# Attention projections of a decoder layer: one fp32 matmul each in place of three fp16 matmuls on split operands

## The diff under test

The weights of the projections stay in fp32 as they are loaded, in the space that held their two parts. The input is loaded in fp32 straight into the two buffers that held its halves, and the latents are kept as one fp32 tile each. Every projection is one fp32 matmul per chunk instead of three fp16 matmuls. The units that made the parts (`ph`, `pl`, `xt`, `xl`) leave the orders of units; all others keep their order. The load of a batch's input now waits until the projections of the batch two before it are done, and no longer for the split of the one before it. The scale of 64 that the weight parts carried is gone.

```
-        wp = sb("wp", [P, 2 * W_ALL], F16)
-        wph, wpl = wp[:, 0:W_ALL], wp[:, W_ALL:2 * W_ALL]
+        wp = sb("wp", [P, W_ALL])
...
-        xTh, xTl = [[a[:, i * T:(i + 1) * T].bitcast(F16).rearrange("p (c t) -> p c t", c=DC) for a in xT] for i in range(2)]
-        qch, qcl = sb("qch", [P, T], F16), sb("qcl", [P, T], F16)
+        xTc = [a[:, :].rearrange("p (c t) -> p c t", c=DC) for a in xT]
+        qc = sb("qc", [P, T])
...
                 if u == "load_x":
-                    if b:
-                        sp.wait_ge(a_xT, b)
-                        sp.wait_ge(p_xT, b)
-                    sp.dma_start(x_sb[:, :, :], x_cols[:, :, b * T:(b + 1) * T]).then_inc(x_ld, 16)
+                    if b >= 2:
+                        sp.wait_ge(pe_qkv, b - 1)
+                        sp.wait_ge(pe_qk, (b - 1) * 4)
+                    sp.dma_start(xTc[b % 2], x_cols[:, :, b * T:(b + 1) * T]).then_inc(x_ld[b % 2], 16)
...
-                elif u == "x_low":
-                    pool.wait_ge(a_xT, b + 1)
-                    nc.gpsimd.tensor_tensor(xTl[b % 2], x_sb[:, :, :], xTh[b % 2], ALU.subtract).then_inc(p_xT, 1)
...
-                    nc.vector.scalar_tensor_tensor(qcl[:, :], ps_q[:, 128:128 + T], 1.0 / W_SCALE, qch[:, :], ALU.mult,
-                                                   ALU.subtract).then_inc(v_qc, 1)
...
-                    nc.vector.tensor_scalar(kvh[:, :], ps_kvT[0:KVR, 0:T], g_sb[:, 0:1], None, ALU.mult).then_inc(v_kvh, 1)
-                    dve.wait_ge(v_kvh, b + 1)
-                    nc.vector.scalar_tensor_tensor(kvl[:, :], ps_kvT[0:KVR, 0:T], g_sb[:, 0:1], kvh[:, :], ALU.mult,
-                                                   ALU.subtract).then_inc(v_kvT, 1)
+                    nc.vector.tensor_scalar(kvT[:, :], ps_kvT[0:KVR, 0:T], g_sb[:, 0:1], None, ALU.mult).then_inc(v_kvT, 1)
...
                     for t in range(TT):
-                        rows = slice(t * P, (t + 1) * P)
                         for c in range(DC):
-                            three(ps_kv[:, t * KVR:(t + 1) * KVR], (x_h[:, c, rows], x_l[:, c, rows]),
-                                  w_part(W_KV + c * KVR, KVR), c == 0, c == DC - 1)
+                            mm(ps_kv[:, t * KVR:(t + 1) * KVR], x_b[:, c, t * P:(t + 1) * P], w_part(W_KV + c * KVR, KVR),
+                               start=(c == 0), stop=(c == DC - 1), skip_group_check=True)
...
-                    once(pw_lo, 2)
-                    pe.wait_ge(v_qc, b + 1)
+                    loaded_once(1)
+                    pe.wait_ge(a_qc, b + 1)
                     s = ps_qk[k % 2]
-                    three(s[:, 0:T], w_part(W_QR + k * P, P), (qch[:, :], qcl[:, :]))
+                    mm(s[:, 0:T], w_part(W_QR + k * P, P), qc[:, :], start=True, stop=True)
                     for c in range(DC):
-                        last = three(s[:, T:2 * T], w_part(W_KR + c * H * RD + k * P, P),
-                                     (xTh[b % 2][:, c, :], xTl[b % 2][:, c, :]), c == 0, c == DC - 1)
+                        last = mm(s[:, T:2 * T], w_part(W_KR + c * H * RD + k * P, P), xTc[b % 2][:, c, :], start=(c == 0), stop=(c == DC - 1))
...
-                    three(s[:, 0:T], w_part(W_QC + k * P, P), (qch[:, :], qcl[:, :]))
-                    three(s[:, T:2 * T], w_part(W_KC + k * P, P, KVR), (kvh[:, :], kvl[:, :])).then_inc(pe_ct, 1)
+                    mm(s[:, 0:T], w_part(W_QC + k * P, P), qc[:, :], start=True, stop=True)
+                    mm(s[:, T:2 * T], w_part(W_KC + k * P, P, KVR), kvT[:, :], start=True, stop=True).then_inc(pe_ct, 1)
```

More of the change, by code:

```diff
@@ L123 @@
 SCALAR_ORDER = """
[L124 to L143, removed]
+sq.0 qc.0 wh0.0 wh1.0 mk.0 ca0.0 ca1.0 wh2.0 ct0.0 ct1.0 sq.1 qc.1 mc0.0 mc1.0 mc2.0 cx.0 ca2.0 mc3.0 mc4.0 ca3.0
@@ new lines @@
+mc5.0 mc6.0 mc7.0 wh3.0 va.0 ca0.1 ca1.1 ct0.1 vc.0 sq.2 qc.2 wh0.1 ct1.1 se0.0 se1.0 se2.0 ca2.1 ca3.1 se3.0 se4.0
+wh1.1 sv0.0 se5.0 se6.0 se7.0 sv1.0 sv2.0 wh2.1 sv3.0 ca0.2 ca1.2 ca2.2 sb.0 va.1 ca3.2 sq.3 ct0.2 qc.3 se0.1 se1.1
+ss.0 ct1.2 se2.1 se3.1 st0.0 st1.0 wh3.1 st2.0 se4.1 st3.0 se5.1 sv0.1 wh0.2 se6.1 se7.1 sv1.1 sv2.1 sv3.1 ca0.3 ca1.3
+cx.1 wh1.2 sb.1 va.2 wh2.2 ce0.0 ce1.0 ce2.0 ce3.0 ct0.3 cv0.0 ce4.0 sq.4 ss.1 qc.4 ce5.0 ce6.0 cv1.0 cv2.0 ce7.0
+ca2.3 st0.1 st1.1 cv3.0 ca3.3 wh3.2 st2.1 st3.1 se0.2 se1.2 se2.2 vc.1 sv0.2 se3.2 cb.0 ct1.3 cx.2 sv1.2 se4.2 wh0.3
@@ new lines @@
+se5.2 se6.2 se7.2 ca0.4 sv2.2 ce0.1 sv3.2 ce1.1 ce2.1 ce3.1 ca1.4 sb.2 va.3 ce4.1 cv0.1 x2.0 ce5.1 ss.2 ct0.4 sq.5
+ce6.1 qc.5 ce7.1 cv1.1 st0.2 cv2.1 st1.2 wh1.3 wh2.3 ca2.4 vc.2 cv3.1 se0.3 se1.3 se2.3 se3.3 ct1.4 st2.2 st3.2 ca3.4
+cb.1 se4.3 sv0.3 sv1.3 se5.3 se6.3 se7.3 sv2.3 ce0.2 cx.3 sv3.3 ce1.2 ce2.2 sb.3 x2.1 cv0.2 ca0.5 ca1.5 wh3.3 va.4
+ce3.2 sq.6 ce4.2 ce5.2 cv1.2 ce6.2 ce7.2 qc.6 ss.3 ct0.5 ct1.5 se0.4 se1.4 cv2.2 st0.3 st1.3 cv3.2 ca2.5 st2.3 sv0.4
+se2.4 ca3.5 se3.4 se4.4 se5.4 st3.3 cb.2 sv1.4 sv2.4 ca0.6 ca1.6 vc.3 se6.4 se7.4 ce0.3 ce1.3 sv3.4 cv0.3 cx.4 ca2.6
@@ new lines @@
+ce2.3 sb.4 va.5 x2.2 sq.7 ce3.3 ce4.3 ct0.6 ce5.3 ss.4 qc.7 ce6.3 cv1.3 st0.4 st1.4 st2.4 ce7.3 ca3.6 cv2.3 cv3.3
+st3.4 se0.5 se1.5 se2.5 vc.4 se3.5 sv0.5 se4.5 cb.3 ct1.6 sv1.5 ca0.7 ca1.7 se5.5 se6.5 se7.5 sv2.5 ce0.4 sv3.5 cx.5
+ca2.7 ce1.4 ce2.4 sb.5 ce3.4 ca3.7 ce4.4 ce5.4 cv0.4 ce6.4 ss.5 x2.3 ce7.4 va.6 cv1.4 st0.5 st1.5 st2.5 cv2.4 cv3.4
+ct0.7 vc.5 ct1.7 se0.6 se1.6 se2.6 se3.6 sv0.6 st3.5 cb.4 wh0.4 wh1.4 sv1.6 se4.6 se5.6 se6.6 se7.6 sv2.6 ce0.5 sv3.6
+ce1.5 va.7 cx.6 sb.6 ce2.5 ce3.5 cv0.5 ce4.5 ce5.5 cv1.5 ce6.5 ss.6 ce7.5 cv2.5 x2.4 st0.6 st1.6 st2.6 wh2.4 vc.6
@@ L144 @@
+se0.7 cv3.5 se1.7 wh3.4 se2.7 st3.6 cb.5 se3.7 sv0.7 wh0.5 wh1.5 se4.7 se5.7 sv1.7 se6.7 se7.7 sv2.7 wh2.5 sv3.7 wh3.5
+cx.7 sb.7 ce0.6 ce1.6 wh0.6 ce2.6 gx.4 cv0.6 ce3.6 ce4.6 ce5.6 ss.7 cv1.6 ce6.6 ce7.6 st0.7 cv2.6 st1.7 cv3.6 wh1.6
+x2.5 st2.7 st3.7 vc.7 gw0.4 wh2.6 gw1.4 cb.6 gw2.4 ce0.7 ce1.7 ce2.7 ce3.7 cv0.7 ce4.7 ce5.7 wh3.6 ce6.7 ce7.7 cv1.7
+gw3.4 cv2.7 cv3.7 wh0.7 wh1.7 cb.7 x2.6 gw4.4 wh2.7 wh3.7 x2.7 fh.4
 """
 VECTOR_ORDER = """
-pl0.0 pl1.0 kv.0 la.0 wl0.0 ro0.0 ro1.0 ro2.0 kt.0 pl2.0 ro3.0 wl1.0 ct0.0 ct1.0 kv.1 wl2.0 la.1 kt.1 ro0.1 ro1.1
@@ L147 @@
[L147 to L161, removed]
@@ L162 @@
-wl2.6 cs.6 lg.5 wl3.6 gh3.4 ge.4 co.7 gS2.4 wl0.7 gh4.4 wl1.7 gS3.4 cw.7 gS4.4 cl.7 gR.4 cs.7 lg.6 wl2.7 wl3.7 lg.7
-fl.4
+kv.0 la.0 wl0.0 ro0.0 ro1.0 ro2.0 kt.0 ro3.0 wl1.0 ct0.0 ct1.0 kv.1 wl2.0 la.1 kt.1 ro0.1 ro1.1 ro2.1 ro3.1 sm0.0
+sm1.0 sm2.0 sm3.0 sm4.0 sm5.0 sm6.0 sm7.0 sn.0 kv.2 sc.0 ct0.1 la.2 wl3.0 wl0.1 ct1.1 ro0.2 ro1.2 sm0.1 ro2.2 sm1.1
+sm2.1 wl1.1 ro3.2 sm3.1 sm4.1 kt.2 so.0 sm5.1 sm6.1 sm7.1 sn.1 sw.0 sc.1 sl.0 kv.3 ct0.2 ss.0 la.3 wl2.1 ct1.2 ro0.3
+ro1.3 cm0.0 cm1.0 wl3.1 ro2.3 cm2.0 cm3.0 sm0.2 wl0.2 cm4.0 cm5.0 cm6.0 cm7.0 so.1 sm1.2 cn.0 sm2.2 cc.0 ro3.3 sm3.2
@@ new lines @@
+kt.3 sw.1 sl.1 sm4.2 ss.1 sm5.2 kv.4 sm6.2 la.4 wl1.2 ct0.3 sm7.2 sn.2 ro0.4 ro1.4 cm0.1 cm1.1 sc.2 wl2.2 wl3.2 co.0
+ro2.4 cm2.1 cm3.1 cm4.1 cm5.1 ct1.3 cm6.1 cw.0 cm7.1 ro3.4 cn.1 cl.0 cc.1 sm0.3 cs.0 sm1.3 so.2 kt.4 wl0.3 sm2.3 sw.2
+sl.2 sm3.3 ss.2 sm4.3 sm5.3 lg.0 sm6.3 ct0.4 kv.5 sm7.3 la.5 sn.3 sc.3 cm0.2 cm1.2 cm2.2 cm3.2 wl1.3 ro0.5 ro1.5 ro2.5
+ct1.4 co.1 cm4.2 sm0.4 cm5.2 cm6.2 cm7.2 cn.2 cw.1 cc.2 kt.5 sm1.4 cl.1 sm2.4 ro3.5 cs.1 so.3 sm3.4 sm4.4 sm5.4 sm6.4
+sw.3 sm7.4 wl2.3 sn.4 lg.1 sl.3 ss.3 kv.6 sc.4 la.6 ct0.5 wl3.3 ct1.5 ro0.6 cm0.3 cm1.3 cm2.3 cm3.3 ro1.6 ro2.6 sm0.5
@@ new lines @@
+co.2 cm4.3 cm5.3 cm6.3 cm7.3 cn.3 cc.3 ro3.6 cw.2 kt.6 cl.2 sm1.5 sm2.5 so.4 sm3.5 cs.2 sm4.5 sm5.5 kv.7 sw.4 sl.4
+lg.2 ss.4 sm6.5 ct0.6 sm7.5 la.7 sn.5 ro0.7 ro1.7 ro2.7 sc.5 cm0.4 cm1.4 co.3 cm2.4 cm3.4 ro3.7 cm4.4 cm5.4 cm6.4
+cm7.4 ct1.6 cw.3 cn.4 cl.3 cc.4 sm0.6 sm1.6 sm2.6 so.5 kt.7 cs.3 sw.5 sl.5 sm3.6 ss.5 sm4.6 sm5.6 sm6.6 sm7.6 sn.6
+sc.6 lg.3 cm0.5 cm1.5 cm2.5 ct0.7 ct1.7 cm3.5 co.4 cm4.5 cm5.5 cm6.5 cm7.5 wl0.4 cn.5 cw.4 cl.4 cc.5 sm0.7 sm1.7 sm2.7
+so.6 sm3.7 wl1.4 sw.6 cs.4 sl.6 sm4.7 ss.6 sm5.7 sm6.7 sm7.7 sn.7 sc.7 cm0.6 cm1.6 wl2.4 cm2.6 co.5 wl3.4 cm3.6 cm4.6
@@ L164 @@
+cm5.6 wl0.5 cw.5 cl.5 wl1.5 cs.5 cm6.6 cm7.6 cn.6 cc.6 wl2.5 so.7 wl3.5 sw.7 lg.4 sl.7 g1.4 wl0.6 ss.7 g2.4 g3.4 cm0.7
+cm1.7 cm2.7 co.6 gh0.4 cm3.7 cm4.7 cm5.7 gh1.4 gS0.4 cm6.7 cm7.7 gh2.4 cn.7 cc.7 wl1.6 cw.6 gS1.4 cl.6 wl2.6 cs.6 lg.5
+wl3.6 gh3.4 ge.4 co.7 gS2.4 wl0.7 gh4.4 wl1.7 gS3.4 cw.7 gS4.4 cl.7 gR.4 cs.7 lg.6 wl2.7 wl3.7 lg.7 fl.4
 """
 GPSIMD_ORDER = """
-xl.0 lr.0 xl.1 ro0.0 ad0.0 ro1.0 ad1.0 lo0.0 ro2.0 ro3.0 lo1.0 lr.1 ad2.0 lo2.0 ad3.0 lo3.0 xl.2 cx.0 ro0.1 ro1.1
-ad0.1 ro2.1 ro3.1 ad1.1 lr.2 lo0.1 xl.3 ad2.1 ad3.1 lo1.1 lo2.1 lo3.1 ro0.2 ro1.2 ad0.2 ro2.2 ad1.2 ad2.2 ro3.2 ad3.2
@@ L168 @@
[L168 to L172, removed]
@@ L173 @@
-ke.6 sr.7 cx.7 ss.7 cr.6 ke.7 cr.7 gg.4
+lr.0 ro0.0 ad0.0 ro1.0 ad1.0 lo0.0 ro2.0 ro3.0 lo1.0 lr.1 ad2.0 lo2.0 ad3.0 lo3.0 cx.0 ro0.1 ro1.1 ad0.1 ro2.1 ro3.1
+ad1.1 lr.2 lo0.1 ad2.1 ad3.1 lo1.1 lo2.1 lo3.1 ro0.2 ro1.2 ad0.2 ro2.2 ad1.2 ad2.2 ro3.2 ad3.2 sr.0 lr.3 lo0.2 ss.0
```

(105 more changed lines are left out.)

## What the kernel has to compute

```
kv_c = x @ W_kv                                # 256 -> 64
kv_c = kv_c * rsqrt(mean(kv_c * kv_c) + EPS) * g_kv
q_c = x @ W_q                                  # 256 -> 128
k_content = heads(kv_c @ W_kdec, 16);  v = heads(kv_c @ W_vdec, 16)
q_content = heads(q_c @ W_qdec, 16)            # 16 heads of 16
k_rope = heads(x @ W_krope, 32);  q_rope = heads(q_c @ W_qrope, 32)   # 16 heads of 32
...  # rotation, softmax(q k^T) v, output projection, cross-attention, experts
```

## Where the time went without the edit

| what | before |
|---|---|
| median of 3 runs | 670.7 us |
| the profiled execution, its span | 664.9 us |
| TensorE (PE) busy | 586.4 us, 88% |
| VectorE (DVE) busy | 515.6 us, 78% |
| ScalarE (ACT) busy | 408.3 us, 61% |
| GpSimd (POOL) busy | 296.5 us, 45% |
| chain that ended last | PE 62%, issue 13%, DVE 12%, POOL 6%, ACT 4%, DMA 2% |

### Its profile

The page is one execution under the profiler, slowest core; times in us unless marked ns, Lnnn a source line. Parts: engine busy times, 40 slices in busy tenths (PEclk is TensorE's granted clock), DMA queues, the critical chain, the costliest instruction groups (busy, mean ns, idle before and its releaser), DMA issues.

```text
span 664.9 us, 21311 instructions
## 1 busy us (share of the span) xinstructions
PE 586.4 (88%) x7553; PEld 432.8 (65%) x7553; DVE 515.6 (78%) x1101; ACT 408.3 (61%) x879; POOL 296.5 (45%) x247
## 2 busy tenths in 40 slices
PE   2669989999999999999997687789999999999990
PEld 1347656676766676666564455668888888888860
DVE  5887999997986887787787878688866766666665
ACT  4435767877678676777887686366544444444454
POOL 3889567542464655410212010335354444444434
PEclk9899999999999999999999799799999999999996
DMA  9445261352233222305354023322233333333535
GB/s 285 143 107 144 74 204 43 106 137 63 70 93 105 65 57 49 81 6 165 105 168 136 1 77 115 128 36 41 41 57 50 50 50 50 50 49 50 128 73 142
DMA packets 39921, 59.76 MB, mean 90 GB/s; under 512 B 6832, under 2 KB 27568, under 8 KB 39696
## 3 DMA queue, kind: packets, MB, share of 16 engines
q1 hardware_dynamic: 31952, 47.66, 24.0%
q0 software_dynamic: 7488, 10.23, 9.5%
q10 hardware_dynamic: 384, 0.52, 0.3%
HBM read 34.15 MB, written 11.67 MB: 69 GB/s over the span
## 4 chain that ended last, share of the span: by engine, by line
PE 62%; issue 13%; DVE 12%; POOL 6%; ACT 4%; DMA 2%; SPq 0%; ACTq 0%; DVEq 0%; POOLq 0%
PE bank L1810 10%; PE bank L1812 5%; PE bank L1400 4%; PE bank L1426 3%; PE scores L1800 3%; PE scores L1802 3%; PE scores L1457 3%; PE scores L1801 3%; DVE mxc L1174 3%; PE bank L1379 3%; PE bank L1800 2%; PE bank L1802 2%; PE bank L1801 2%; DVE mx L1139 2%; PE bank L1380 2%
## 5 line engine op out<-in xcount | busy, mean ns | idle before, releaser
L797 ACT ACTIVATE probs<-scores 128x768 f32<-128x768 f32 (+1 forms) x128 | 114.6, 917 | 47.4 <-PE scores L1433 30.6
L660 POOL DMA_INDIRECT acc_rows<-x,slot_row x39 | 64.3, 1649 | 106.7 <-DVE x L1306 95.7
L1810 PE MATMUL bank<-w_sb,wp 128*128 x312 | 109.7, 379 | 1.3 <-DVE wp L1293 1.3
L1174 DVE TENSOR_REDUCE mxc<-scores 128x4 f32<-128x1024 f32 x64 | 76.2, 1219 | 15.0 <-PE scores L1473 14.4
L1812 PE MATMUL bank<-w_sb,wp 128*128 x312 | 85.1, 273 | 0.0
L868 ACT ACTIVATE probs<-scores,b_sb 128x128 f32<-128x128 f32 x160 | 45.6, 368 | 55.9 <-PE scores L1802 55.9
L868 ACT ACTIVATE probs<-bank,b_sb 128x128 f32<-128x128 f32 x152 | 43.3, 368 | 51.5 <-PE bank L1802 51.5
L1291 DVE CAST wp<-probs 128x512 f16<-128x512 f32 x78 | 34.2, 439 | 49.3 <-ACT probs L868 49.2
L594 POOL TENSOR_TENSOR rstd<-rstd,minus_half 128x2 f32<-128x2 f32 x16 | 14.1, 879 | 121.8 <-DVE rstd L950 121.8
L1139 DVE TENSOR_REDUCE mx<-scores 128x6 f32<-128x768 f32 x64 | 59.6, 951 | 7.8 <-PE scores L1433 7.3
L1800 PE MATMUL scores<-xT,w_sb 128*128 128x128 f16 x320 | 60.2, 222 | 3.3 <-DVE xT L988 3.3
(11 more groups left out here) (288 smaller groups left out, 1699.0 us busy)
## 6 DMA issues: line engine op xcount, KB each, us to landing
w_sb<-w_sb SPq DMA_DIRECT2D x184, 64.0 KB, 2.2
wstage<-in_w_exp SPq DMA_DIRECT2D x16, 512.0 KB, 3.8
w_sb<-in_w_exp SPq DMA_DIRECT2D x8, 512.0 KB, 5.0
wp<-in_w_exp SPq DMA_DIRECT2D x8, 512.0 KB, 3.4
x_sb<-in_x_by_feature SPq DMA_DIRECT2D x8, 256.0 KB, 3.8
ctx_raw<-in_ctx SPq DMA_DIRECT2D x8, 256.0 KB, 3.0
x_res<-in_x SPq DMA_DIRECT2D x8, 256.0 KB, 3.3
x_rows<-x SPq DMA_DIRECT2D x8, 256.0 KB, 2.4
```

Source lines behind the costliest of these rows:

```text
L660: nc.gpsimd.indirect_dma_start(out=acc_rows[:, :], out_offset=bass.IndirectOffsetOnAxis(ap=slot_row[:, n:n + 1], axis=0), in_=yb[n % 2], i ...
L797: nc.scalar.activation(probs[:, 2 * (k % 4):2 * (k % 4) + 2, 0:cols], ps_p[pair[u, k, b]][:, :, 0:cols], ACT.Exp, scale=(SELF_SCALE, CROSS ...
L1174: nc.vector.tensor_reduce(mxc[:, 2 * k:2 * k + 2, :], ps_p[pair[u, k, b]][:, :, :].rearrange("p h (a k) -> p h a k", a=2), axis=AX.X, op=A ...
L1810: mm(o[:, 0:2 * D], ah[:, u, f, :], weights(e, at, 2 * D), start=(f == 0), stop=(f == FC - 1), skip_group_check=True)
```

## Expected

TensorE was taken as the bound from about 60 us to the end of the attention, GpSimd before that. 670.7 us plus 19 for fp32 matmuls minus 6 for splits gave about 684; predicted 683 us, range 672 to 692.

## Timing with the edit

New time over old: 1.0424, so slower.

The changed kernel takes 700.17 us (median of 4 runs, 698.48 to 701.44) against 671.42 us before: 1.0424 times as long, 95% interval 1.037 to 1.0478. It is slower, as forecast, but by 29 us where 12 were forecast, and outside the range of 672 to 692 us. The two profiled spans differ by more, 699.4 against 664.9 us, since the profiled execution before lies at the short end of its runs (666.0 to 673.3 us).

The account below looks back on a forecast made before the run.

Parts of the forecast that it names:

- the fp32 matmuls (+19 us): Projections on TensorE: fp32 matmuls cost 3 us a batch, about 19 us over the six and a half batches without slack.
- the splits (-6 us): Start of the kernel: removing the input's split and later splits from the saturated GpSimd stretch gives back 6 us.
- One fp32 matmul at 0.45 us against three fp16 ones at 0.33 us: Projections of 256 columns on TensorE: each trade costs 0.125 us more, 2.5 us for the 20 triples of a batch.
- The 0.5 us that were added for the latents of a batch: Four latent triples of 64 columns on TensorE: fp32 weight loads hide badly, losing perhaps 0.5 us more a batch.
- six and a half batches: Batches after the first one and a half, where TensorE has slack: these pay the fp32 matmuls, about 19 us.
- the sum of 684 us: Whole kernel: 670.7 + 19 - 6, about 684 us; the time predicted was 683 us.

## Review

### Why the direction was right and the size wrong

**The main cause of the surplus was not in the sum at all: a wait that the change moved.** The changed kernel took 29 us more than before, where 12 were forecast. The forecast added the fp32 matmuls (+19 us) and took off the splits (-6 us), and never priced the new condition of the input load. With the input going straight into the two buffers that the matmuls read, its load has to wait until the rope projections of the batch two before it are done; before, it waited for the split of the batch before it, and that split needed only the rope projections of the batch three before the load's. So the load of batch 5 was issued at 91.73 us before and at 109.18 us after. The loads go out in the written order of one queue, so whatever stands behind the input waits too: pieces of expert weights, and the moves of the heads. ScalarE also works through its list in order and stands at the split of those weights, and TensorE then waits for a copy that ScalarE holds behind it. Two runs show the price from both sides. With a third input buffer, so that a load waits for the batch three before it again and the orders stay, the changed kernel goes from 700.2 to 687.1 us. With the wait alone put into the kernel before, fp16 matmuls and all, that goes from 671.1 to 684.5 us. So 13.1 to 13.4 of the 29 us are this wait, a term that the sum had at nothing.

**It struck more than once, early in the pipeline.** The latents of batch 2 start at 44.09 us after the change and at 41.27 us with the third buffer; the stretch from there to the output projection of batch 0 takes 36.9 against 33.7 us; that from the output projection of batch 0 to that of batch 1 takes 35.5 against 31.0 us. The sum, 10.4 us, is there by 116 us. Before the third buffer was tried, 7 to 11 us were expected from it, counted from two stops of ScalarE alone (3.54 and 6.40 us), and so that too came out short.

**One fp32 matmul at 0.45 us against three fp16 ones at 0.33 us: right.** The 0.5 us that were added for the latents of a batch, as an estimate, measured 0.58 us (0.94 us after, 0.36 before). In the stage between the output projections of batches 1 and 6, 86 matmuls of 256 columns and 4 groups of latents run; at 0.127 and 0.58 us more for each that is 10.9 + 2.3 = 13.2 us. To see this price without the moved wait, take the changed kernel with a third input buffer and with ScalarE's function table loaded at the head of its program, which took 684.2 us. There the stage takes 226.5 us (from 103.92 to 330.42); before, 214.25 us (from 103.88 to 318.13): 12.3 us more. TensorE fills it in both (idle for 6.4 of 226 us and for 7.0 of 214 us), so the time goes into the end. When one of the three matmuls of each rope projection was left out of that kernel, 5.9 of the 7.3 us of matmul time left out came back in the stage. The Trainium skill, "FP8 and Floating Point Precision", section "TensorE Precision Notes", says that true fp32 takes four passes through the array; the trace agrees, 0.454 us for an fp32 matmul against 0.109 us for an fp16 one, about 4.2 times.

**6 us given back at the start by the removed splits: wrong, but so was the count of batches that pay.** In the kernel with the third buffer and the early table the latents of batch 2 start at 39.14 us against 40.78 us before, so the start gave 1.6 us, not 6. The removed low part of `q_c` brought the first rope projection nearer to the latents of batch 0 (1.1 us behind them and no longer 2.7), but these latents in fp32 take 3.8 us on the path where the fp16 ones took 2.1, and so they take back most of it. In both kernels the records of this first stretch last about twice as long as later (2.02 us for two fp32 matmuls of 256 columns, later 1.08), although the row of 8 to 12 us lists a granted clock of 1.00; why is not shown. The first input also landed later in this trace (8.89 against 7.44 us, from a load issued at 2.70 us in both; the kernel before with the late load, whose first loads are the same, has 8.67 us); with that set aside the start gave about 3 us, an estimate. On the other side not six and a half batches paid the fp32 matmuls in full but those of the stage from 104 us on, 4.3 batches by its 86 matmuls at 20 a batch; at 104 us that kernel stood level with before (103.92 against 103.88 us). The two errors cancel, which is luck: the sum of 684 us is what the kernel measures with the moved wait and the table load out of the way, 684.2 us.

**A second small thing was moved, not removed.** ScalarE's function table had been loaded while the weights came in, ahead of their split. With the splits gone, its first activation is one that waits for TensorE, and the load of 1.28 us fell behind it, at 12.24 us. An activation of one column at the head of ScalarE's program brought the output projection of batch 1 forward by 2.1 us, read from one trace of each kernel; the 2.9 us by which the median fell (687.1 to 684.2 us) lie within the intervals. The Trainium skill, "ScalarE: Activation LUTs", section "What ACT_TABLE_LOAD costs", gives about 1283 ns for the load itself; the trace has 1.28 us.

**Of the 29 us** thus about 13 are the moved wait and about 13 remain with the third buffer and the early table in place (684.2 against 671.1 us), of which the stage that TensorE fills shows 12.3. The other 2.9 us are what the median fell by with the early table, which the intervals do not show to be more than noise. Open: from the output projection of batch 6 to the last cross projection, where no projection of the diff runs, the changed kernel takes 95.4 us and that with the third buffer and the early table 95.0, the kernel before 90.0. From 310 to 450 us ScalarE waits 6.5 and 6.2 us for late expert weights, against 2.6 us before. With the third of the rope matmuls left out the stretch took 91.0 us and that wait was 3.2 us, and with the late load alone in the kernel before 93.5 and 3.0 us, so it does not go with the fp32 matmuls alone; no run took it apart, and the profiled execution before was a short one.
